# Attention scratch regrouped for whole-row fetches, and a small transfer issued from ScalarE

## What was changed

The scratch gets an axis order in which the 24 rows of one fetch lie one after another, and both sides of a fetch are described as 24 rows of 1024 elements (before, the source was described as 3 x 8 rows). A store becomes two, one for each pair of samples, with 128 rows on the side of the tile and 32 x 4 on that of the scratch. The columns of the projection weights are reordered to match (HEADS). The transfer of `neg_rows` goes from SyncE's queue to ScalarE's, right behind ScalarE's own copy.

```diff
--- before.py
+++ after.py
@@ -101,7 +101,7 @@
     k.proj_in = [a[f"proj{m}"] for m in range(4)]
     k.rope = sb("rope", [128, 2, S])
     k.ones_rows = sb("ones_rows", [128, 1])
-    k.scratch = [[nc.dram_tensor(f"{o}_rows{n}", (G, 2, 3, 128, 2, S), F32).ap() for o in "kq"] for n in range(2)]
+    k.scratch = [[nc.dram_tensor(f"{o}_rows{n}", (G, 2, PER, 3, HD, QUADS, 2, S), F32).ap() for o in "kq"] for n in range(2)]
     k.wq, k.wk, k.wv, k.wo, k.bo = [], [], [], [], []
     everywhere = lambda name: a[name].partition_broadcast(128)
     loads = [(k.x[:], a["x"]), (k.ident[:], a["c_ident"]), (k.mask1[:], a["c_mask"]),
@@ -283,7 +283,7 @@
     gb = lambda g: slice(g * GT, (g + 1) * GT)
     split3 = lambda x: x.rearrange("p (t s) -> p t s", s=S)
     quad = lambda x, q: x[:, q * S:q * S + S]
-    LOADS, STORES = 4 * 16, 3 * 16
+    LOADS, STORES = 4 * 16, 6 * 16
 
     def nothing(*_):
         return None
@@ -355,17 +355,18 @@
                 sp.wait_ge(h_r[o], g + 1)
                 sp.wait_ge(l_r[o], g + 1)
                 for slot, src in enumerate((high, low, high) if o == 0 else (high, high, low)):
-                    sp.dma_start(scr[n][o][g, :, slot].rearrange("a p b s -> p a b s"),
-                                 r2(src[:]).rearrange("p (a b) s -> p a b s", b=2)).then_inc(sent_r[o], 16)
+                    for pair in range(2):
+                        sp.dma_start(scr[n][o][g, pair, :, slot].rearrange("j d q b t -> (d q) j (b t)"),
+                                     r2(src[:, 2 * pair:2 * pair + 2, :]).rearrange("p b t -> p (b t)")).then_inc(sent_r[o], 16)
 
             def fetch(p, o, dst, wide, done):
                 g = 2 * p // GT
                 sp.wait_ge(sent_r[o], STORES * (g + 1))
-                rows = scr[n][o][g, p % 2].rearrange("s (j c) b t -> j s (c b t)", j=PER)
+                rows = scr[n][o][g, p % 2].rearrange("j s d q b t -> j (s d) (q b t)")
                 for j in range(PER):
                     at = slice(SLOTS * j, SLOTS * j + 3 * HD)
                     sp.dma_start(r2(dst[at, j] if wide else dst[at]).rearrange("p q b s -> p (q b s)"),
-                                 rows[j].rearrange("s (d w) -> s d w", d=HD)).then_inc(done, 16)
+                                 rows[j]).then_inc(done, 16)
 
             def for_scores(p):
                 after(sp, s_r, 2 * QUADS * (p - 1))
@@ -379,11 +380,6 @@
                 after(sp, st_r, 2 * QUADS * (p - 1))
                 fetch(p, 0, k.kd[p % 2], False, kd_in[p % 2])
                 fetch(p, 1, k.q2exp[p % 2], True, q2_in[p % 2])
-
-            def negative(b):
-                sp.wait_ge(nc_r, b + 1)
-                at = k.q2exp[b // 2 % 2][NEGMAX:NEGMAX + 2, :, :, b % 2, :]
-                sp.dma_start(r2(at).rearrange("p j q s -> p (j q) s"), k.negr[b % 2][:]).then_inc(neg_in[b % 2], 16)
 
             load_ctx(0)
             load_ctx(1)
@@ -406,8 +402,6 @@
                     for_scores(b // 2 + 1)
                 if b % 2 == 1 and b + 1 < B:
                     for_probs(b // 2 + 1)
-                if b < B:
-                    negative(b)
 
         @block.gpsimd
         def _(pool):
@@ -483,6 +477,9 @@
                 if b > 1:
                     act.wait_ge(neg_in[b % 2], 16 * (b // 2))
                 act.activation(k.negr[b % 2][:], NG[0:2 * H, 0:S], ACT.Copy).then_inc(nc_r, 1)
+                act.wait_ge(nc_r, b + 1)
+                at = k.q2exp[b // 2 % 2][NEGMAX:NEGMAX + 2, :, :, b % 2, :]
+                act.dma_start(r2(at).rearrange("p j q s -> p (j q) s"), k.negr[b % 2][:]).then_inc(neg_in[b % 2], 16)
 
             def out(t):
                 act.wait_ge(ot_r, t + 1)
@@ -1278,7 +1275,7 @@
             place.close()
 
 
-HEADS = np.array([(PER * q + j) * HD + d for j in range(PER) for d in range(HD) for q in range(QUADS)])
+HEADS = np.array([(PER * q + j) * HD + d for d in range(HD) for q in range(QUADS) for j in range(PER)])
 TURNED = HEADS // HD * HD + (HEADS + HD // 2) % HD
```

## The computation

```python
def _L0_xattn_ref(Q, K, V, WQ, WK, WV, WO, bO):
    q = (Q @ WQ.T).reshape(N, ql, HEADS, DK)
    k = (K @ WK.T).reshape(N, kl, HEADS, DK)
    v = (V @ WV.T).reshape(N, kl, HEADS, DV)
    compat = jnp.einsum('nqhk,nlhk->nhql', q, k) / jnp.sqrt(jnp.float32(DK))
    compat = jnp.where(causal, compat, -jnp.inf)
    weights = jax.nn.softmax(compat, axis=3)
    attn = jnp.einsum('nhqk,nkhv->nqhv', weights, v).reshape(N, ql, HEADS * DV)
    return attn @ WO.T + bO
...
x = x + _L0_xattn_ref(_layernorm(x, axis=-1), ctx_1024, ctx_1024, ...)
x = x + _L0_ffn_ref(_layernorm(x, axis=-1), ...)
x = x + _L1_xattn_ref(_layernorm(x, axis=-1), ctx_1024, ctx_1024, ...)   # with biases and two rotations, no mask
x = x + _L1_ffn_ref(_layernorm(x, axis=-1), ...)
```

## Where the time went without the edit

| what | before |
|---|---|
| median time, us | 934.91 |
| profiled execution's own time, us | 935.15 |
| its span, us | 933.4 |
| TensorE matmul busy, us (share) | 613.6 (66%) |
| VectorE / GpSimd / ScalarE busy, us | 415.0 / 357.7 / 309.0 |
| transfers in SyncE's hardware queue, share of 16 DMA engines | 20.3% |

### Its profile

One profiled execution on the slowest core, in us unless ns is written; L12 is line 12 of the kernel. 1 busy time (PEld: TensorE's weight loads), 2 busy tenths in 40 slices (PEclk: granted clock), 3 DMA queues, 4 the chain that ended last, 5 costly groups with the idle time before them and its releaser, 6 DMA issues. The chain is left out here.

```text
span 933.4 us, 10574 instructions
## 1 busy us (share of the span) xinstructions
PE 613.6 (66%) x3172; PEld 425.7 (46%) x3186; DVE 415.0 (44%) x904; ACT 309.0 (33%) x634; POOL 357.7 (38%) x366
## 2 busy tenths in 40 slices
PE   0437645567555999935446657577225999999964
PEld 0114333334334777712123434344124877887842
DVE  6223414333384444464314434333463545656465
ACT  0112222223434877710112323224303233434341
POOL 6102212222353877774202102000753655666623
PEclk9967778887856999965556878768557999999998
DMA  2322344211000000002222313120405432142000
GB/s 87 131 114 88 121 131 135 107 79 65 2 1 0 1 1 0 0 23 75 108 111 84 111 78 115 78 80 8 180 1 166 138 108 79 57 125 68 12 12 12
DMA packets 37396, 67.54 MB, mean 72 GB/s; under 512 B 5009, under 2 KB 20513, under 8 KB 36449
## 3 DMA queue, kind: packets, MB, share of 16 engines
q1 hardware_dynamic: 37344, 66.91, 20.3%
HBM read 52.61 MB, written 13.76 MB: 71 GB/s over the span
## 5 line engine op out<-in xcount | busy, mean ns | idle before, releaser
L614 PE MATMUL bank<-q2exp,kd 128*128 128x512 f32 x128 | 65.0, 593 | 115.2 <-DMA q2exp<-neg_rows 113.4
L479 ACT ACTIVATE pt<-bank 128x512 f32<-128x512 f32 x128 | 69.5, 595 | 155.8 <-PE bank L614 155.8
L1073 POOL TENSOR_TENSOR z_low<-hw,z_high 128x512 fp32r<-128x512 f32 x64 | 82.7, 1304 | 85.2 <-ACT z_high L1155 81.6
L542 DVE TENSOR_REDUCE negm<-bank 128x4 f32<-128x512 f32 x128 | 83.1, 688 | 71.2 <-PE bank L604 70.2
L441 POOL TENSOR_SCALAR_AFFINE_SELECT pt<-pt 128x512 f32<-128x512 f32 x64 | 39.2, 637 | 165.5 <-ACT pt L479 165.4
L909 POOL TENSOR_TENSOR z_low<-hw,z_high 128x512 fp32r<-128x512 f32 x64 | 83.1, 1298 | 34.1 <-ACT z_high L947 32.5
L614 PEld LDWEIGHTS bank<-q2exp,kd 128*128 128x128 f32 x128 | 30.2, 258 | 135.2 <-issue 130.0
L882 PE MATMUL bank<-z_high,proj_high 128*128 128x512 f32 x192 | 77.5, 403 | 12.4 <-POOL z_low L1073 9.6
L604 PE MATMUL bank<-kexp,q 128*128 128x512 f32 x128 | 71.5, 633 | 10.7 <-DMA q<-q_rows 9.8
L883 PE MATMUL bank<-z_high,proj_low 128*128 128x512 f32 x192 | 76.8, 400 | 0.0
L884 PE MATMUL bank<-z_low,proj_high 128*128 128x512 f32 x192 | 75.3, 392 | 0.0
(11 more groups left out here) (195 smaller groups left out, 1243.6 us busy)
## 6 DMA issues: line engine op xcount, KB each, us to landing
wb<-wrows SPq DMA_DIRECT2D x64, 256.0 KB, 3.3
kexp<-k_rows SPq DMA_DIRECT2D x64, 96.0 KB
q<-q_rows SPq DMA_DIRECT2D x64, 96.0 KB
kd<-k_rows SPq DMA_DIRECT2D x64, 96.0 KB
q2exp<-q_rows SPq DMA_DIRECT2D x64, 96.0 KB
k_rows<-k_high SPq DMA_DIRECT2D x16, 256.0 KB, 2.7
q_rows<-q_high SPq DMA_DIRECT2D x16, 256.0 KB, 2.7
proj<-in_proj SPq DMA_DIRECT2D x4, 1024.0 KB, 7.8
```

Of the source, the lines that this page charges most:

```text
L479: act.activation(k.pt[q][:], split3(ST[q % 2][:]), ACT.Exp, scale=SCALE).then_inc(exp_r, 1)
L542: dve.tensor_reduce(k.negm[:, b % 2, :, q], split3(SC[q % 2][:]), AX.X, ALU.max, negate=True).then_inc(max_r, 1)
L614: pe.matmul(ST[q % 2][:], k.kd[p % 2][:, q, h, :], k.q2exp[p % 2][:, :, q, h, :], start=True, stop=True).then_inc(st_r, 1)
L1073: pool.tensor_tensor(k.zl[v % Z][:], k.hw[v % 2][:], r2(k.zh[v % Z][:]), ALU.subtract).then_inc(low_r, 1)
```

## A guess before measuring

The prediction took TensorE to be waiting for transfers, chiefly the maximum's row behind slow fetches. It summed 935 - 100 (row) - 6 (first fetch) + 25 (ScalarE) - 6 (clock) = 848 us, range 815 to 880.

## On the chip

The kernel now needs 11.1% less time.

The changed kernel takes 830.87 us (median of 4 runs, 827.05 to 835.82) against 935.89 us for the kernel before, run beside it on the same chip. The ratio is 0.8887, with a 95% interval of 0.8824 to 0.895. It is faster by 11%.

The account below looks back on a forecast made before the run.

Parts of the forecast that it names:

- The main cause: Before the transposed scores, TensorE waits 113.4 us for the 16 KB maximum's row, queued behind fetches on three of 16 engines.
- A pair's 1.57 MB: Fetches for one pair of samples: some 20 us on three engines, 8 us at 197 GB/s with 24 rows on both sides.
- 100 us off the wait for the row: Before the transposed scores, 100 of the 113.4 us that TensorE waits for the negated maximum's row go away.
- the row's own queue: Maximum's row, in its own queue, should land in the 3.6 us or so that TensorE has other work.
- 6 us off the first fetches: TensorE's wait for the first fetch shrinks by some 6 us.
- 25 us back through ScalarE: ScalarE waits for its copy and issues the row's transfer ahead of `ot`; about 0.8 us x 32 = 25 us added.
- 6 us off by TensorE's clock: The granted clock, 0.50 to 0.59 around TensorE's waits, should rise, taking 6 us off.
- Twice as many stores at no cost but SyncE's issue time: Stores to the scratch double in number and cost SyncE only issue time; no term in the sum.
- The strongest way to the other side: Row still shares engines with fetches and lands late, ScalarE's issue adds 25 us: 960 us; slower by over 1% 0.02.

## Review

### Why the prediction was right, and which term was off

The prediction was 848 us (815 to 880), and 830.87 us was measured: the right direction, inside the range, 17 us too high.

- **The main cause was named rightly.** A fetch whose source was described as 3 x 8 rows ran on three of the 16 DMA engines (share 0.20, 74 to 78 GB/s), and the 16 KB row of the negated maximum stood behind 1.57 MB of fetches per pair of samples. With 24 rows on both sides the share is 0.75, which is 12 engines, at 187 GB/s. The runs show it from both sides: the new layout alone, with the row still on SyncE's queue, took 811.93 us, and the whole change with the source forced back to 3 x 8 rows by a padding row took 933.75 us, against 935.93 us before. So the new layout alone is worth 124 us. The stretches that the prediction read as fetches alone also held the last packets of some stores; the reading stands, since with only the row's issue moved to ScalarE a stretch without stores showed 0.19 and 78 GB/s. A pair's 1.57 MB, for which 8 us were predicted, take 8.4 us at the measured 187 GB/s. The Trainium skill ("DMA: Bandwidth & Descriptors", on why a DMA increments its semaphore by 16) has the rule that the engine count is the largest up to 16 that divides both outermost sizes; the shares of 0.20, 0.19 and 0.75 agree with 3, 3 and 12.
- **100 us off the wait for the row.** It measured 97.8 (113.4 to 15.6 us). But the prediction explained part of it by the row's own queue, ScalarE's, and that part is small: with fast fetches and the row on SyncE's queue the wait was 24.5 us, so the second queue is worth about 9 us of waiting.
- **6 us off the first fetches.** It measured 6.8 (19.4 to 12.6 us).
- **25 us back through ScalarE.** It measured 24.3 (the wait of the output projection for `ot`, ScalarE's copy of the turned attention output, 29.8 to 54.1 us). The row's issue took 0.62 us of ScalarE's queue plus the wait for the row's copy, ahead of the copy of `ot`; with the row issued from SyncE in the new layout the wait was 30.8 us again, and the kernel took 0.8696 of the time before instead of 0.8887, some 18 us less. Taken by itself, this half of the change loses.
- **6 us off by TensorE's clock: the step that was mis-sized.** The prediction took the clock for a small correction around the waits, read at one wait, and gave no working for its 6 us. TensorE's busy time fell by 29.9 us (613.6 to 583.7) for the same 3172 matmuls. Of this, 28.5 us lie in the two attentions. The granted clock, an average between the levels of 1.2 and 2.4 GHz (0.50 and 1.00), rose from 0.79 to 0.91 of full speed in the first attention and from 0.72 to 0.84 in the second; TensorE was busy at 0.50 for 196 us before and for 123 us after. The trace before shows the price of a long wait in the instructions behind it: two transposed scores took 0.70 us after TensorE had stood 2.29 us, in a stretch granted 1.00, and 1.19 us after it had stood 7.18 us, in a stretch granted 0.59. The waits for the row stood in 26 places over both attentions. In the new layout alone, where those waits are mostly gone, the busy time was 578.9 us; with the row's issue alone moved to ScalarE, where half of them stay and others come instead (23.6 us more for `ot`, 18.1 us in front of the scores), it was 617.3 us. The Trainium skill ("TensorE: Matmul & The Clock Gate", Part 1) describes two levels of the clock, half and full; the stretches granted 0.50 and 1.00 agree. With 29.9 for 6, the predicted sum of 848 would have been 824 us; the measured time lies 7 us above that.
- **Twice as many stores at no cost but SyncE's issue time.** Their issues took 58.7 us of SyncE where they took 33.0 before. The layout alone gained its 124 us with them; whether they cost TensorE anything was not isolated.
- **The strongest way to the other side** was that the small row would still land late among the fetches and ScalarE's issue would come on top (960 us). It did not occur in the changed kernel. With the row's issue alone moved to ScalarE, the fetches still on three engines, a weaker form of it did: the wait for the row was 55.3 us, `ot` cost 23.6 us more, and 924.31 us were measured.

### What to carry to other kernels

A DMA share that stays at a small whole number of sixteenths while a fetch runs (here 0.19 to 0.20, three of 16) points to the shape of the transfer: look at the outermost dimension on both sides before moving issues between queues. A short transfer that waits long is often the victim of the large ones ahead of it, and making those faster was worth far more here (124 us) than a queue of its own (12 us by itself, and a loss of 18 us on top of the faster fetches). Before moving an issue to a compute engine, look at what that engine does next in its order, since the issue and its wait go in front of that.

### What the runs showed of the hardware that was not expected

- Twelve engines carried fetches at 187 GB/s, 15.6 GB/s each, where three carried 78 GB/s, 26 GB/s each. Four times the engines gave 2.4 times the rate. The same 6144 packets of 4 KB took 163 ns each on average on three engines and 246 ns on twelve. What holds the rate there was not tried.
- The issue itself became shorter. The issue of one 96 KB fetch took 0.68 us on SyncE (median of 256) in the kernel before and 0.37 us in the changed kernel; with the scratch padded, so that the fetches ran on three engines again, it took 0.68 us. Whether this goes by the number of engines or by the extra dimension in the description of the source was not separated. The issue is not what made the fetches slow: a pair's 16 issues at 0.68 us take 10.9 us, and its 1.57 MB take 20 us at 78 GB/s. Four issues at a time, first in the kernel before, then in the changed one, then with the padded scratch:

```profile
530.34 2.84 SPq L367 DMA_DIRECT2D q2exp<-q_rows  x4
...
135.62 1.65 SPq L368 DMA_DIRECT2D q<-q_rows  x4
...
176.26 2.88 SPq L368 DMA_DIRECT2D q2exp<-q_rows  x4
```
